# The last two low halves of the first weight in a row, the input quantised ahead of the finished units, and another order of the last loads

## The chip, the cores and the metric

One Trainium2 chip, all eight cores, one program on each. Core n computes batch element n; the cores share no data. The metric is device time in microseconds of the slowest core, from the launch to the end of the program. One core has TensorE (PE in the profile), VectorE (DVE), ScalarE (ACT), GpSimd (POOL) and SyncE (SP), each with its own instruction stream in a fixed order; they meet only at semaphores. SP issues nearly all DMA transfers.

## The reference

```
x: (8, 512, 2048) f32, weight w and w2: (2048, 2048) f32, lora_A: (5, 2048, 32), lora_B: (2048, 32)
y   = x @ w.T + 0.5 * (x @ lora_A[label]) @ lora_B.T        # per batch element
s   = max(|y| over the row, 1e-8) / 127;  yq = int8(round(y / s))
s2  = max(|w2| over the row, 1e-8) / 127; w2q = int8(round(w2 / s2))
out = x + (yq @ w2q.T) * s * s2.T
```

Both quantisations need a whole row: the scale of a row of y is known only when all 16 blocks of 128 columns of y are done, and the scale of an output column needs one row of w2.

## The kernel before

**The first product.** The first weight comes in 16 blocks (k = 0 to 15) of 128 output columns, 1 MB each, through two buffers of w_raw. A block is split into two f16 parts, a high and a low half, so that three f16 products give y in enough bits. For each block from the third on ScalarE takes the sum of absolute values (`w_sum`, line 370), GpSimd takes the maximum of that over the partitions (`w_over_partitions`, 321), VectorE makes a power-of-two factor of it (`w_scales`, 529, three tiny operations), ScalarE writes the high half (`w_high`, 375) and VectorE the low half (`w_low`, 539); `b_high` and `b_low` do the same for the 32-wide LoRA factor. SP may load block k (`load_w`, 263) only after `w_low` and `b_low` of block k-2.

TensorE works in units (`products`, 783): for blocks 0 to 12 one unit is all 512 rows of x, 48 matmuls of 512 columns; blocks 13, 14 and 15 are done as two half units each, of 256 rows: units 13, 14, 15 are the first half of the rows for the three blocks, units 16, 17, 18 the second half. A unit ends with the LoRA product (`lora_up`, 796, line 800). A unit starts when `w_low` of its block is done. ScalarE takes each finished unit out of PSUM (`take_y`, 379: the absolute value, then y itself), VectorE folds it into the running maximum (`y_largest`, 569).

**The scales of y.** When the first three half units are in, TensorE transposes the maxima (`turn_tops(0)`, 820, placed inside unit 16), VectorE makes scale and factor (`half_scales(0)`, 598), TensorE spreads the factor over the partitions (`spread_factors(0)`, 826, inside unit 17), VectorE writes y as int8 (`quantise(0)` and `quantise(1)`, 612, two operations each, one `quantise` for 128 rows), ScalarE turns that into bf16 (`y_to_ints`, 397). The same follows for the second half of the rows, with `turn_tops(1)` inside output unit 0 and `spread_factors(1)` inside output unit 1.

**The second weight.** w2 also comes in 16 blocks j through two buffers. VectorE takes the maximum of a block (`w2_largest`, 579, line 582), GpSimd takes it over the partitions (`w2_over_partitions`, 326), VectorE makes scale, inverse and int8 values (`w2_scales`, 585, lines 588, 590 and 594), ScalarE turns these into bf16 (`round_w2`, 391). SP may load block j (`load_w2`, 268) only after `w2_scales(j-2)`; `w2_scales(j)` waits for `round_w2(j-1)`. In the steady rounds k = 4 to 15 the second weight runs four blocks behind the first.

**The output.** Sixteen output units (`out_unit`, 833), each 16 matmuls of 512 columns: units 0 to 3 are rows 0 to 255 against column groups 0 and 1, units 4 to 7 the other rows against the same groups, units 8 to 11 all rows against group 2, units 12 to 15 all rows against group 3. A column group q needs w2 blocks up to 4q+3. There are four PSUM banks, so unit n (from 4 on) waits until VectorE has read unit n-4. VectorE ends each unit with `finish` (622): line 628 scales it out of PSUM, line 633 adds x, which SP has loaded once more as four tiles of 128 rows (`x_again`, 1 MB each, placed over the f16 x and so loaded only after unit 18). SP stores the result.

The order on each engine is written out by hand at the end of its block. On VectorE, after the last round, the four remaining blocks of w2 (12 to 15), the scales of y, the four `quantise` and the 16 `finish` are interleaved (689 to 714). On SP the loads of w2 blocks 12 to 15 come first, then the wait for unit 18, then the four loads of `x_again`, then the stores (291 to 299).

Of the kernel before, what the change touches and what calls it, by code (L numbers as in the profile page):

```python
# [48 lines left out]
def build_program(nc, T, D, R, L):  # L49
    C = D // P  # L50
    NB = D // P
# [25 lines left out]
    LAG = 4  # L77
# [5 lines left out]
    half_done = [UNITS - split_last, UNITS]  # L83
    out_units = [(q, t) for qs, ts in (((0, 1), (0, 1)), ((0, 1), (2, 3)), ((2,), (0, 1, 2, 3)), ((3,), (0, 1, 2, 3)))
                 for q in qs for t in ts]
# [8 lines left out]
    with ExitStack() as ctx:  # L94
# [157 lines left out]
        @block.sync  # L252
        def _(sp):
            def load_x(n):
                g, h = divmod(n, PIECES // GROUPS)
                sp.dma_start(x_raw[:, piece(n), :], xt[g][:, h * CP:(h + 1) * CP, :]).then_inc(x_loaded[n], DMA)

            def load_w_part(k, g):
                last = P if g == GROUPS - 1 else 0
                cols = slice(g * QUARTER, (g + 1) * QUARTER + last)  # L260
                sp.dma_start(w_raw[:, k, cols], w[k][:, cols]).then_inc(w_part_loaded[k][g], DMA)  # L261

            def load_w(k):
                sp.wait_ge(w_low_ready, w_count(k - RAW_SLOTS))
                sp.wait_ge(b_ready, k - RAW_SLOTS + 1)
                sp.dma_start(w_raw[:, k % RAW_SLOTS, :], w[k]).then_inc(w_loaded[k % RAW_SLOTS], DMA)

            def load_w2(j):
                if j == 0:
                    sp.wait_ge(low_spread, 1)  # L270
                elif j >= RAW_SLOTS:
                    sp.wait_ge(w2_scaled, j - RAW_SLOTS + 1)
                sp.dma_start(w2_raw[:, j % RAW_SLOTS, :, :, :], w2[j]).then_inc(w2_loaded[j % RAW_SLOTS], DMA)

            for g in range(GROUPS):
                load_w_part(0, g)
                load_x(2 * g)
                load_x(2 * g + 1)
                load_w_part(1, g)
                if g == 0:  # L280
                    sp.dma_start(labels[:, :], label).then_inc(label_loaded, DMA)
            load_w(2)
            load_w(3)
            load_w(4)
            load_w2(0)
            load_w2(1)
            load_w(5)
            for k in range(6, NB):
                load_w(k)
                load_w2(k - LAG)  # L290
            for j in range(NB - LAG, NB):
                load_w2(j)
            sp.wait_ge(y_done, UNITS)
            for t in range(NT):
                sp.dma_start(x_again[:, t, :], x[t * P:(t + 1) * P, :]).then_inc(x_again_loaded[t], DMA)
            for n, (q, t) in enumerate(out_units):
                sp.wait_ge(result_ready, n + 1)
                sp.dma_start(out[t * P:(t + 1) * P, q * BANK:(q + 1) * BANK], result[:, n % RESULTS, :]
                             ).then_inc(result_stored[n % RESULTS], DMA)
            for n in range(RESULTS):  # L300
                sp.wait_ge(result_stored[n], DMA * len(range(n, len(out_units), RESULTS)))
# [39 lines left out]
        def _(act):  # L341
# [37 lines left out]
            def take_y(u):  # L379
                k, first, n = units[u]  # L380
                if u >= 2:
                    act.wait_ge(y_tops_ready, u - 1)
                if u < EARLY:
                    act.wait_ge(y_early_taken, u + 1)
                    copy(abs_ps[u % 2][:, 0:n], y[:, k, first:first + n], ACT.Abs).then_inc(y_abs_ready, 1)
                else:
                    act.wait_ge(y_done, u + 1)
                    copy(abs_ps[u % 2][:, 0:n], unit_bank(u), ACT.Abs, scale=w_unscale[:, k:k + 1]).then_inc(y_abs_ready, 1)
                    copy(y[:, k, first:first + n], unit_bank(u), ACT.Copy, scale=w_unscale[:, k:k + 1]).then_inc(y_taken, 1)

            def round_w2(j):
                q, m = divmod(j, PER_Q)
                act.wait_ge(w2_scaled, j + 1)
                copy(w2_ints[:, q, :, m * P:(m + 1) * P].rearrange("p (c l) n -> p c l n", l=2),  # L394
                     w2_bytes[:, :, :, :].rearrange("p c n l -> p c l n"), ACT.Copy).then_inc(w2_rounded, 1)

            def y_to_ints(t, h):
                blocks = slice(h * NB // 2, (h + 1) * NB // 2)
                act.wait_ge(y_bytes_ready, 2 * t + h + 1)
                copy(y_ints[:, blocks, t * P:(t + 1) * P], bytes_at(t)[:, blocks, :], ACT.Copy).then_inc(y_ints_ready, 1)  # L400
# [36 lines left out]
            for k in range(LAG + 1, NB):  # L437
                while taken < done_with[k - SLOTS]:
                    take_y(taken)
                    taken += 1  # L440
                w_high(k)
                b_high(k)
                if k + 1 < NB:
                    w_sum(k + 1)
                round_w2(k - LAG - 1)
            take_y(13)
            take_y(14)
            round_w2(11)
            take_y(15)
            round_w2(12)  # L450
            take_y(16)
            y_to_ints(0, 0)
            y_to_ints(0, 1)
            take_y(17)
            y_to_ints(1, 0)
            y_to_ints(1, 1)
            take_y(18)
            round_w2(13)
            for t in (2, 3):
                y_to_ints(t, 0)  # L460
                y_to_ints(t, 1)
            round_w2(14)
            round_w2(15)

        @block.vector
        def _(dve):
# [62 lines left out]
            def w_scales(k):  # L529
                at = slice(k, k + 1)  # L530
                dve.wait_ge(w_all_ready, k - EARLY + 1)
                step(v.tensor_scalar(w_power[:, at].bitcast(I32), w_all[:, at].bitcast(I32), EXPONENT_BITS, None,
                                     ALU.bitwise_and))
                step.settle()
                step(v.tensor_scalar(w_unscale[:, at], w_power[:, at], W_FLOOR, 1.0 / TOP, ALU.max, ALU.mult))
                step.settle()
                v.reciprocal(w_factor[:, at], w_unscale[:, at]).then_inc(w_factor_ready, 1)  # L537
# [47 lines left out]
            def w2_scales(j):  # L585
                scale = w2_scale[:, j * P:(j + 1) * P]
                dve.wait_ge(w2_top_ready, j + 1)
                step(v.tensor_scalar(scale, scale, EPS, 1.0 / Q_MAX, ALU.max, ALU.mult))  # L588
                step.settle()
                step(v.reciprocal(w2_inverse[:, j % 2, :], scale))  # L590
                step.settle()
                if j > 0:
                    dve.wait_ge(w2_rounded, j)
                v.tensor_tensor(w2_bytes[:, :, :, :], w2_raw[:, j % RAW_SLOTS, :, :, :],  # L594
                                w2_inverse[:, j % 2, :].unsqueeze(1).unsqueeze(3).to_broadcast([P, C // 2, P, 2]), ALU.mult
                                ).then_inc(w2_scaled, 1)
# [78 lines left out]
            take_early(1)  # L675
            take_early(2)
            seen = 0
            for k in range(LAG, NB):
                if k > LAG:
                    w_low(k)  # L680
                    b_low(k)
                while seen < done_with[k - SLOTS]:
                    y_largest(seen)
                    seen += 1
                w2_largest(k - LAG)
                if k + 1 < NB:
                    w_scales(k + 1)
                w2_scales(k - LAG)
            y_largest(13)
            y_largest(14)  # L690
            w2_largest(12)
            y_largest(15)
            w2_scales(12)
            half_scales(0)
            y_largest(16)
            w2_largest(13)
            quantise(0)
            quantise(1)
            y_largest(17)
            w2_scales(13)  # L700
            y_largest(18)
            w2_largest(14)
            half_scales(1)
            finish(0)
            quantise(2)
            quantise(3)
            finish(1)
            finish(2)
            w2_scales(14)
            finish(3)  # L710
            w2_largest(15)
            w2_scales(15)
            for n in range(4, len(out_units)):
                finish(n)

        @block.tensor
        def _(pe):
# [143 lines left out]
            arriving_products(3)  # L861
            lora_up(3)
            for u in range(4, UNITS):
                products(u, {half_done[0]: {6: lambda: turn_tops(0)}, half_done[0] + 1: {6: lambda: spread_factors(0)}}.get(u))
                lora_up(u)
            for n in range(len(out_units)):
                out_unit(n, {0: {12: lambda: turn_tops(1)}, 1: {10: lambda: spread_factors(1)}}.get(n))


# [25 lines left out]
```

## Time and profile before

| | |
|---|---|
| time, median of 3 runs | 277.48 us (276.61 to 277.54) |
| the profiled execution | 276.66 us, of which the span of the slowest core (core 5) is 274.9 us |
| spans of the eight cores | 266.4 to 274.9 us; core 1 273.7 us |
| busy on core 5 | PE 250.2 us (91%), DVE 218.9 (80%), ACT 144.4 (53%), POOL 32.1 (12%) |
| chain that ended last, by engine | DVE 49%, issue 19%, PE 11%, DMA 8%, ACT 4%, POOL 4% |

A timeline row has the start in us from the start of the span, the time taken, the engine, the line, the operation with output and input, and a count; in brackets stands how long the engine was idle before it and what ended the idle time. Rows with a count are several instructions merged. Instructions on one engine overlap a little at their ends, so the step from one start to the next is the better measure of what an instruction costs in a row of them. PE's matmuls are pipelined: a busy PE need not be at its peak.

The granted clock of TensorE is given as a share of 2.4 GHz: 1.00 is 2.4 GHz, 0.50 is 1.2 GHz.

### The profile page before, as it was taken

To read this page: it belongs to the slowest core of one execution; us is meant where nothing else is said; L and a number is where in the kernel's file an instruction comes from. 1 tells how busy PE (TensorE), PEld (TensorE's weight loads), DVE (VectorE), ACT (ScalarE), POOL (GpSimd) and SP (SyncE) were. 2 spreads that over 40 slices of the span, in tenths; PEclk is the share of its full clock that TensorE was granted. 3 is DMA by queue.
4 is the path that set the end of the run, shared out by engine and by line. 5 is a ranking of instruction groups with operands and counts; after the bars stand their busy time and mean duration, and the time that the engine had idled before them with its cause. 6 is when DMAs were issued, how large, how long until landed. Compare 5 with 4: busy or idle time off the path is not lost.

```text
span 274.9 us, 3210 instructions; the slowest of 8 cores (266.4 to 274.9 us)
## 1 busy us (share of the span) xinstructions
PE 250.2 (91%) x1257; PEld 142.4 (52%) x1257; DVE 218.9 (80%) x251; ACT 144.4 (53%) x150; POOL 32.1 (12%) x39
## 2 busy tenths in 40 slices
PE   0599999999999999999999999777999989599992
PEld 0387778764444444444444448656984434234440
DVE  1464798999999999999999999989899199864442
ACT  2696839467386687678679669443363062200000
POOL 0110000012131311212122131111011000100000
PEclk9999999999999999999999999979999999869998
DMA  6997070792434855855765675044402994042222
GB/s 96 309 320 244 7 289 35 224 306 103 163 141 176 277 196 171 303 173 178 279 212 191 229 241 200 30 153 155 143 12 104 296 355 163 0 152 78 79 76 78
DMA packets 9743, 47.66 MB, mean 173 GB/s; under 512 B 1216, under 2 KB 1216, under 8 KB 5376
## 3 DMA queue, kind: packets, MB, share of 16 engines
q1 hardware_dynamic: 9648, 47.19, 50.8%
q0 software_dynamic: 80, 0.26, 0.3%
q8 instruction: 10, 0.16, 0.2%
q14 instruction: 5, 0.04, 0.1%
HBM read 43.25 MB, written 4.19 MB: 173 GB/s over the span
## 4 chain that ended last, share of the span: by engine, by line
DVE 49%; issue 19%; PE 11%; DMA 8%; ACT 4%; POOL 4%; SPq 3%; POOLq 0%; DVEq 0%
DVE w_part L582 11%; PE bank L844 11%; DVE w_halves L541 11%; DMA w_raw<-w 8%; DVE w_inverse L590 5%; DVE w_bytes L594 4%; POOL w_scale L328 4%; DVE y_tops L577 4%; DVE x_halves L522 3%; DVE x_raw L517 2%; DVE y L618 2%; DVE b_stack L493 2%; ACT x_abs L349 1%; DVE w_scale L588 1%; SPq L261 1%
## 5 line engine op out<-in xcount | busy, mean ns | idle before, releaser
L790 PE MATMUL bank<-x_halves,w_halves 128*128 128x512 f16 (+1 forms) x240 | 81.6, 340 | 4.1 <-DVE w_halves L541 4.1
L791 PE MATMUL bank<-x_halves,w_halves 128*128 128x512 f16 (+1 forms) x240 | 81.5, 339 | 0.0
L792 PE MATMUL bank<-x_halves,w_halves 128*128 128x512 f16 (+1 forms) x240 | 81.4, 339 | 0.0
L844 PE MATMUL bank<-w_ints,y_ints 128*128 128x512 bf16 x256 | 59.0, 393 | 4.0 <-DVE result L628 3.1
L844 PEld LDWEIGHTS bank<-w_ints,y_ints 128*128 128x128 bf16 x256 | 25.5, 101 | 36.3 <-issue 5.2
L394 ACT ACTIVATE w_ints<-w_bytes 128x2048 bf16<-128x2048 int8 x16 | 30.4, 1900 | 25.0 <-DVE w_bytes L594 25.0
L377 ACT ACTIVATE w_halves<-w_raw,w_factor 128x2048 f16<-128x2048 f32 x13 | 26.0, 2001 | 24.8 <-DVE w_factor L537 24.8
L594 DVE TENSOR_TENSOR w_bytes<-w_raw,w_inverse 128x2048 int8<-128x2048 f32 x16 | 36.7, 2292 | 0.6
L582 DVE TENSOR_REDUCE w_part<-w_raw 128x128 f32<-128x2048 f32 x16 | 36.4, 2277 | 0.0
L790 PEld LDWEIGHTS bank<-x_halves,w_halves 128*128 128x128 f16 x240 | 23.7, 99 | 24.3 <-issue 6.9
L792 PEld LDWEIGHTS bank<-x_halves,w_halves 128*128 128x128 f16 x240 | 23.7, 99 | 18.4
L791 PEld LDWEIGHTS bank<-x_halves,w_halves 128*128 128x128 f16 x240 | 23.7, 99 | 17.2
L541 DVE SCALAR_TENSOR_TENSOR w_halves<-w_raw,w_factor,w_halves 128x2048 f16<-128x2048 f32 x13 | 30.5, 2345 | 0.0
L323 POOL PARTITION_ALL_REDUCE w_all<-w_top x13 | 18.2, 1400 | 96.2 <-ACT w_ints L372 53.7
L628 DVE SCALAR_TENSOR_TENSOR result<-bank,y_scale,w_scale 128x512 f32<-128x512 f32 x16 | 12.0, 748 | 15.6 <-PE bank L844 15.6
L372 ACT ACTIVATE w_ints<-w_raw 128x2048 bf16<-128x2048 f32 x11 | 21.0, 1909 | 5.7 <-DMA w_raw<-w 5.7
L328 POOL PARTITION_ALL_REDUCE w_scale<-w_part x16 | 11.4, 711 | 93.8 <-DVE w_part L582 93.8
L730 PE MATMUL bank<-early_high,w_early 128*128 128x512 f32 x32 | 11.0, 463 | 9.8 <-ACT early_high L346 9.7
L633 DVE TENSOR_TENSOR result<-result,x_again 128x512 f32<-128x512 f32 x16 | 11.1, 692 | 6.5 <-DMA x_again<-x 5.9
L590 DVE RECIPROCAL w_inverse<-w_scale 128x128 f32<-128x128 f32 x16 | 15.3, 953 | 0.6
L400 ACT ACTIVATE y_ints<-y 128x1024 bf16<-128x1024 int8 x8 | 8.3, 1055 | 14.0 <-DVE y L618 13.7
L353 ACT ACTIVATE x_halves<-x_raw 128x1024 f16<-128x1024 f32 x8 | 8.4, 1053 | 11.8 <-DVE x_raw L517 11.8
(88 smaller groups left out, 273.1 us busy)
## 6 DMA issues: line engine op xcount, KB each, us to landing
w_raw<-w SPq DMA_DIRECT2D x16, 1024.0 KB, 5.0
w_raw<-w SPq DMA_DIRECT2D x14, 1088.0 KB, 6.3
x_raw<-xt SPq DMA_DIRECT2D x8, 512.0 KB, 11.0
x_again<-x SPq DMA_DIRECT2D x4, 1024.0 KB, 14.1
out<-result SPq DMA_DIRECT2D x16, 256.0 KB, 2.0
w_raw<-w SPq DMA_DIRECT2D x6, 256.0 KB, 8.8
w_raw<-w SPq DMA_DIRECT2D x2, 320.0 KB, 17.4
labels<-label SPq DMA_DIRECT2D x1, 0.5 KB, 8.9
```

What stands on the lines that cost most here:

```text
L328: nc.gpsimd.partition_all_reduce(w2_scale[:, j * P:(j + 1) * P], w2_part[:, j % 2, :], P, bass.bass_isa.ReduceOp.max).then_inc(w2_top_read ...
L372: copy(scratch(k), w_block(k).rearrange("p (c n) -> p c n", c=C), ACT.Abs, accum_out=w_top[:, k:k + 1]).then_inc(w_top_ready, 1)
L377: copy(half(k, 0), w_block(k), ACT.Copy, scale=w_factor[:, k:k + 1]).then_inc(w_high_ready, 1)
L394: copy(w2_ints[:, q, :, m * P:(m + 1) * P].rearrange("p (c l) n -> p c l n", l=2), w2_bytes[:, :, :, :].rearrange("p c n l -> p c l n"), A ...
L541: v.scalar_tensor_tensor(out=half(k, 1), in0=w_block(k), scalar=w_factor[:, k:k + 1], in1=half(k, 0), op0=ALU.mult, op1=ALU.subtract).then ...
L582: v.tensor_reduce(w2_part[:, j % 2, :], w2_raw[:, at, :, :, :].rearrange("p c n l -> p n c l"), AX_XY, ALU.max, apply_absolute_value=True) ...
L590: step(v.reciprocal(w2_inverse[:, j % 2, :], scale))
L594: v.tensor_tensor(w2_bytes[:, :, :, :], w2_raw[:, j % RAW_SLOTS, :, :, :], w2_inverse[:, j % 2, :].unsqueeze(1).unsqueeze(3).to_broadcast( ...
L790: mm(bank, wh[:, c, :], x_halves[:, 0, c, cols], start=c == 0, stop=False)
L791: mm(bank, wh[:, c, :], x_halves[:, 1, c, cols], start=False, stop=False)
L792: mm(bank, wl[:, c, :], x_halves[:, 0, c, cols], start=False, stop=False)
L844: last = mm(bank[:, :], y_ints[:, c, t * P:(t + 1) * P], w2_ints[:, q, c, :], start=c == 0, stop=c == C - 1)
```

## The change

Nothing that is computed changes. Six orders do:

- **VectorE, end of the first weight.** The rounds stop after k = 13. Then come `w_scales(15)`, the low halves of blocks 14 and 15 with one `y_largest` after each, and only then `w2_largest(10)` and `w2_scales(10)`. Before, the whole w2 block 10 stood between the two low halves.
- **VectorE, scales of y.** `w2_scales(11)` comes after `half_scales(0)`; `w2_largest(11)` comes before `y_largest(15)`.
- **VectorE, the output.** w2 block 12 up to 15 move back, between the `finish` calls: `quantise(2)` and `quantise(3)` now come before `finish(0)`, and one step of a w2 block stands after every one or two `finish`.
- **ScalarE.** `round_w2(9)` to `round_w2(12)` move back to suit; `round_w2(11)` and earlier ones stand ahead of the first `y_to_ints`, `round_w2(12)` and later ones after the last.
- **TensorE.** `turn_tops(0)` goes from chunk 6 of unit 16 to chunk 9, `spread_factors(0)` from chunk 6 of unit 17 to chunk 2, `spread_factors(1)` from chunk 10 of output unit 1 to chunk 5.
- **SP.** The four loads of `x_again` come right after w2 block 13 and the wait for unit 18; w2 block 14 is loaded after the store of result 1, w2 block 15 after the store of result 3.

```diff
 SP
-            for j in range(NB - LAG, NB):
-                load_w2(j)
+            load_w2(12)
+            load_w2(13)
             sp.wait_ge(y_done, UNITS)
             for t in range(NT):
                 sp.dma_start(x_again[:, t, :], x[t * P:(t + 1) * P, :]).then_inc(x_again_loaded[t], DMA)
             for n, (q, t) in enumerate(out_units):
+                if n == 2:
+                    load_w2(14)
+                elif n == 4:
+                    load_w2(15)
                 sp.wait_ge(result_ready, n + 1)
 ScalarE, in the rounds and behind them
-                round_w2(k - LAG - 1)
+                if k < NB - 2:
+                    round_w2(k - LAG - 1)
+            round_w2(9)
             take_y(13)
             take_y(14)
+            round_w2(10)
+            take_y(15)
+            take_y(16)
             round_w2(11)
-            take_y(15)
-            round_w2(12)
-            take_y(16)
             y_to_ints(0, 0)
             ...
             take_y(18)
-            round_w2(13)
             for t in (2, 3):
                 y_to_ints(t, 0)
                 y_to_ints(t, 1)
+            round_w2(12)
+            round_w2(13)
             round_w2(14)
             round_w2(15)
 VectorE
-            for k in range(LAG, NB):
+            for k in range(LAG, NB - 2):
             ...
-                if k + 1 < NB:
-                    w_scales(k + 1)
+                w_scales(k + 1)
                 w2_scales(k - LAG)
+            w_scales(15)
+            w_low(14)
+            b_low(14)
+            y_largest(11)
+            w_low(15)
+            b_low(15)
+            y_largest(12)
+            w2_largest(10)
+            w2_scales(10)
             y_largest(13)
             y_largest(14)
-            w2_largest(12)
+            w2_largest(11)
             y_largest(15)
-            w2_scales(12)
             half_scales(0)
+            w2_scales(11)
             y_largest(16)
-            w2_largest(13)
             quantise(0)
             quantise(1)
             y_largest(17)
-            w2_scales(13)
+            w2_largest(12)
             y_largest(18)
-            w2_largest(14)
             half_scales(1)
-            finish(0)
             quantise(2)
             quantise(3)
+            finish(0)
             finish(1)
+            w2_scales(12)
+            w2_largest(13)
             finish(2)
+            finish(3)
+            w2_scales(13)
+            finish(4)
+            w2_largest(14)
+            finish(5)
             w2_scales(14)
-            finish(3)
+            finish(6)
             w2_largest(15)
+            finish(7)
             w2_scales(15)
-            for n in range(4, len(out_units)):
+            for n in range(8, len(out_units)):
                 finish(n)
 TensorE
-                products(u, {half_done[0]: {6: lambda: turn_tops(0)}, half_done[0] + 1: {6: lambda: spread_factors(0)}}.get(u))
+                products(u, {half_done[0]: {9: lambda: turn_tops(0)}, half_done[0] + 1: {2: lambda: spread_factors(0)}}.get(u))
-                out_unit(n, {0: {12: lambda: turn_tops(1)}, 1: {10: lambda: spread_factors(1)}}.get(n))
+                out_unit(n, {0: {12: lambda: turn_tops(1)}, 1: {5: lambda: spread_factors(1)}}.get(n))
```

## Rows read from the trace of the kernel before

**Rows 1.** The chain that ended last, core 5: start, us, engine, tile, line.
```profile
...
270.57 0.69 DVE result L633
```

**Rows 2.** Timeline of PE, core 5, half units and output units.
```profile
...
191.34 0.44 PE L823 MATMUL low_ps<-ident,y_tops 128*128 128x128 f32 x2 [1.61 <-DVE y_tops L577]
194.48 0.36 PE L800 MATMUL bank<-low_stack,b_stack 128*128 128x256 f32 x1
...
200.30 0.36 PE L800 MATMUL bank<-low_stack,b_stack 128*128 128x256 f32 x1
205.68 0.36 PE L800 MATMUL bank<-low_stack,b_stack 128*128 128x256 f32 x1
...
208.95 0.44 PE L823 MATMUL low_ps<-ident,y_tops 128*128 128x128 f32 x2
...
212.36 0.71 PE L829 MATMUL spread_ps<-ident,y_factor 128*128 128x128 f32 x4
...
221.96 13.97 PE L844 MATMUL bank<-w_ints,y_ints 128*128 128x512 bf16 x64 [0.90 <-ACT y_ints L400]
239.02 30.72 PE L844 MATMUL bank<-w_ints,y_ints 128*128 128x512 bf16 x128 [3.09 <-DVE result L628]
```

**Rows 3.** Timeline of PE, core 1, the first matmul of unit 15.
```profile
...
181.12 0.37 PE L790 MATMUL bank<-x_halves,w_halves 128*128 128x256 f16 x1 [3.68 <-DVE w_halves L541]
```

**Rows 4.** Timeline of DVE, core 5, end of the last rounds.
```profile
...
173.50 0.14 DVE L532 TENSOR_SCALAR w_power<-w_all 128x1 int32<-128x1 int32 x1
...
177.88 2.35 DVE L541 SCALAR_TENSOR_TENSOR w_halves<-w_raw,w_factor,w_halves 128x2048 f16<-128x2048 f32 x1
...
181.25 2.28 DVE L582 TENSOR_REDUCE w_part<-w_raw 128x128 f32<-128x2048 f32 x1
184.36 0.23 DVE L588 TENSOR_SCALAR w_scale<-w_scale 128x128 f32<-128x128 f32 x1 [0.84 <-POOL w_scale L328]
...
187.82 0.95 DVE L577 TENSOR_TENSOR y_tops<-abs_ps,y_tops 128x256 f32<-128x256 f32 x2
...
190.88 0.41 DVE L577 TENSOR_TENSOR y_tops<-abs_ps,y_tops 128x256 f32<-128x256 f32 x1
```

**Rows 5.** Timeline of DVE, core 5, scales of y, quantising and finishing.
```profile
...
195.25 0.42 DVE L601 TENSOR_REDUCE y_top<-low_ps 128x2 f32<-128x256 f32 x1
...
218.90 0.69 DVE L633 TENSOR_TENSOR result<-result,x_again 128x512 f32<-128x512 f32 x1 [5.93 <-DMA x_again<-x]
219.51 4.61 DVE L618 TENSOR_TENSOR y<-y,spread_ps 128x1024 int8<-128x1024 f32 x4
224.04 0.75 DVE L628 SCALAR_TENSOR_TENSOR result<-bank,y_scale,w_scale 128x512 f32<-128x512 f32 x1
...
225.43 0.74 DVE L628 SCALAR_TENSOR_TENSOR result<-bank,y_scale,w_scale 128x512 f32<-128x512 f32 x1
```

**Rows 6.** Timeline of ACT, core 1, the sum of block 15.
```profile
...
168.75 1.91 ACT L372 ACTIVATE w_ints<-w_raw 128x2048 bf16<-128x2048 f32 x1 [1.59 <-DMA w_raw<-w]
```

**Rows 7.** Timeline of POOL, core 1, the maximum of block 15.
```profile
...
170.84 0.40 POOL L323 PARTITION_ALL_REDUCE w_all<-w_top  x1 [5.65 <-ACT w_ints L372]
```

**Rows 8.** Timeline of POOL, core 5, the maximum of block 15.
```profile
...
169.16 1.33 POOL L323 PARTITION_ALL_REDUCE w_all<-w_top  x1 [4.72 <-ACT w_ints L372]
```

**Rows 9.** Timeline of ACT, core 5, the last rounding of w2.
```profile
...
238.33 1.91 ACT L394 ACTIVATE w_ints<-w_bytes 128x2048 bf16<-128x2048 int8 x1 [6.04 <-DVE w_bytes L594]
```

**Rows 10.** Stretch of core 5 behind a PE wait; third number from the end is PEclk.
```profile
...
180.40:184.40 4.00, 4.00 (x23) 2.93 (x24) 3.13 (x4) 1.07 (x3) 0.71 (x1) 0.61 0.45 186
```

**Rows 11.** The same stretch of core 0, seven us long.
```profile
...
177.80:184.80 7.00, 7.00 (x40) 5.13 (x41) 6.06 (x6) 1.09 (x3) 0.71 (x1) 0.61 0.24 101
```

**Rows 12.** Timeline of PE, core 7, output units behind a wait.
```profile
...
235.91 14.42 PE L844 MATMUL bank<-w_ints,y_ints 128*128 128x512 bf16 x66 [1.94 <-DVE result L628]
```

**Rows 13.** The tile x_again, core 5.
```profile
...
DMA to landing us min/median/max: 9.8/14.1/15.9
```

**Rows 14.** DMA issues of the page: KB each, median us to landing.
```profile
...
w_raw<-w SPq DMA_DIRECT2D x16, 1024.0 KB, 5.0
```

## The prediction

> **What bounds the kernel now.** First the spans of the cores: core 5 ends last (274.9 us of the 276.66 us that the profiled execution took, so 1.76 us lie outside the span). Then the chain of waits: its end is the last output matmuls, one `finish` and a store, which ends 3.64 us after VectorE's last operation (270.57 + 0.69 [rows 1] to 274.9). Before that the chain is VectorE nearly throughout. The timeline of PE [rows 2, 3] shows where TensorE pays for it: 3.68 us ahead of unit 15 (`w_low(15)` is late; 3.67 us on core 5), 1.61 us ahead of `turn_tops(0)`, 0.90 us ahead of output unit 4, and 3.09 us ahead of output unit 8, whose bank is free only when `finish(4)` has run, behind w2 block 15 on VectorE. The timeline of VectorE [rows 5] shows 5.93 us in which it only waits for x tile 0, with two `quantise` and all of the finishing queued behind. The last 128 matmuls take 30.72 us where 64 at full clock take 13.97 us (0.216 us each): the clock fell in the 3.09 us wait, worth 2.9 us more.
>
> The changed part begins in the last round but two, and after it VectorE is nearly without a gap; so I follow one chain from its first new operation, `w_scales(15)`, whose start I call S, to the end.
>
> **Where S is.** `w_scales(15)` needs the maximum of block 15, and now VectorE has nothing else queued ahead of it: `w_low(14)`, and with it TensorE's unit 14, wait behind. The load's issue does not change (it waits for `b_low(13)`, as before). Core 1 is the latest core here: the sum begins at 168.75 us after a wait for the load [rows 6], the maximum is there at 170.84 + 0.40 = 171.24 [rows 7]. VectorE is free at 168.69 us there, when `w_low(14)` starts today, so it idles about 2.5 us; on the eight cores this wait comes to between 0.8 and 3.0 us. I take S = 171.2 us on core 1.
>
> On core 5 the same maximum took 1.33 us [rows 8] while `w_low(14)` was running, on core 1 0.40 us as it began near that operation's end. The Trainium skill (SBUF — State Buffer, "Who interferes with whom") says that a VectorE operation with two SBUF inputs and a GpSimd operation that reads SBUF exclude each other for a whole instruction; the trace agrees. By that rule the maximum takes 0.4 us on every core, as VectorE is idle then; without it core 5 would start 1 us later, still ahead of core 1, so the sum is the same.
>
> **The sum from S.** Steps are from core 5, where operations cost the same as on core 1.
>
> 1. To the maximum of unit 15: `w_scales` three tiny operations, the first 0.14 [rows 4], with gaps 0.56 (estimate); two times `w_low`, `b_low`, `y_largest` at 3.37 (177.88 to 181.25); `w2_largest(10)` with GpSimd's answer 3.11 (to 184.36); `w2_scales(10)` 3.46 (to 187.82); two `y_largest`, `w2_largest(11)`, `y_largest(15)` 3.47 (187.82 to 190.88 + 0.41). S + 17.3.
> 2. TensorE: unit 14 starts 0.14 after `w_low(14)`, at S + 3.05. Unit 13 ended on core 1 at 181.12 - 3.68 - 5.38 = 172.06 [rows 2, 3], so TensorE waits 2.2 us where it did not before; by the same sum 2.6 and 2.7 us on cores 2 and 6. In exchange unit 15 follows without a wait. Units at 5.38 bring chunk 9 of unit 16 to S + 17.1, so `turn_tops(0)` waits 0.3 us. From there 3.14 us to the end of unit 16 today (191.34 to 194.48), less nine matmuls of 0.11 now that it stands later: 2.16; unit 17 with `spread_factors(0)` 5.82, unit 18 5.38 [rows 2]. Last LoRA product at S + 30.75. Beside this VectorE does `half_scales(0)` (0.42 [rows 5] and four tiny operations, 1.25), `w2_scales(11)`, two `quantise` (4.53) and `w2_largest(12)`, until S + 30: it is in time for `y_largest(18)` at S + 31.7.
> 3. `turn_tops(1)` 3.27 later (205.68 to 208.95), `spread_factors(1)` five chunks earlier than today: 212.36 - 205.68 - 1.08 = 5.60, and 0.71 for itself; `half_scales(1)` fits between. `quantise(2)` starts at S + 37.05.
> 4. From here VectorE has no gap: two `quantise` 4.53 (219.51 to 224.04), eight `finish` at 1.39 (224.04 to 225.43) 11.1, four `w2_scales` 13.84, three `w2_largest` at 2.2 (the row's 2.28 less overlap) 6.6. `w2_scales(15)` ends at S + 73.15.
> 5. `round_w2(15)` 1.91 [rows 9] and 0.1 on each side: S + 75.2. TensorE would be ready for output unit 12 at S + 73.8 (15.4 us from unit 18's LoRA product through output units 0 to 3, 205.68 to 221.96 - 0.90, then eight at 3.46), so it waits 1.35 us. Four units 13.97 [rows 2], last `finish` 1.48, store 3.64 [rows 1]: S + 94.3.
>
> That is 171.2 + 94.3 = 265.5 us of span, 267.3 us of time, if TensorE's clock stays up.
>
> **What is costed at nothing, and its cover.** The x tiles: SP issues them at S + 31.2 and `finish(0)` needs tile 0 at S + 42.4, so 11.2 us of cover; today the quickest of the four landed after 9.8 us [rows 13], with w2 block 15 in the queue ahead of it. The 5.9 us wait goes; past 11.2 us each us costs one. Moving x on SP puts w2 block 14 behind the store of result 1 and `w2_scales(12)`: issued at S + 47.8, needed at S + 57.6; block 15 issued at S + 56.2, needed at S + 66.05. Landing takes 5.0 us [rows 14], so about 4.7 us are spare. The stores queued behind those two loads are late by up to 4 us, which matters to nobody, as there are eight result buffers. The PSUM banks: output unit 8 needs `finish(4)`, read out at S + 56.95, and is due at S + 60; units 10 and 11 have 1.5 and 1.3 us to spare. The new places of `round_w2` leave each block converted before VectorE needs the buffer.
>
> **The clock.** A wait of TensorE can bring its granted clock from 1.00 (2.4 GHz) to 0.50 (1.2 GHz) here. Of the eight waits of 3.7 us (ahead of unit 15) seven did, of five between 3.08 and 3.14 us four, of those of 1.94 us and less none; behind the 1.94 us on core 7 66 matmuls took 14.42 us, 0.218 each [rows 12]. So the 1.35 us ahead of output unit 12 should cost no clock. The 2.2 to 2.7 us ahead of unit 14 lie between: nothing at one end; at the other the loss on these same half units, (1 - 0.61) x 4 = 1.6 us on core 5 [rows 10] up to (1 - 0.61) x 7 = 2.7 us on core 0 [rows 11], less 0.3 us that `turn_tops(0)` waits anyway. Core 1's wait is nearer to the 1.94 us row, but three late cores end within 0.6 us of each other and one drop among them is enough. I take one of the smaller size: +1.2 us. 267.3 + 1.2 = **268.5 us**; without it 267.3, with the larger size 269.7.
>
> A cross-check from TensorE's side: waits removed 3.67 + 1.61 + 0.90 + 3.09 = 9.3, low clock removed 1.6 + 2.9 = 4.5, new 2.2 + 0.3 + 1.35 + 1.2 = 5.05, and core 1 begins 0.7 us later than core 5: net 8.05, against 276.66 - 268.5 = 8.2. The median of the runs shown, 277.48, is 0.8 us above the profiled execution; I leave this in the range.
>
> **Rivals.**
> - *Clock stays up on all late cores:* 267.3 us. The 1.94 us row speaks for it, the waits of over 3 us against. 0.22.
> - *Low clock twice,* also ahead of output unit 12, if that wait comes out above 2 us: 1.6 to 2.9 more, 270 to 271.5 us. Against it, 1.35 us is well within the waits without a drop. 0.12.
> - *GpSimd and `finish` collide.* In w2 blocks 14 and 15 one `finish` stands between `w2_largest` and `w2_scales`, and its line 633 reads two SBUF tiles. If GpSimd's maximum starts only after that addition has begun, it ends 0.7 us after it, and VectorE waits 0.7 us twice: 269.9 us. Against it: GpSimd starts within 0.2 us, while line 628, which reads PSUM, still runs. The rule cited above decides which of the two goes first. 0.06.
> - *Block 15 lands late and the change does not do what it says:* `w_scales(15)` at the head of VectorE's queue waits, and two low halves in a row come no sooner than one did. Each us past core 1's 2.5 us wait costs one; at 5 us, 271 us. 0.05.
> - *Slower than before:* x tile 0 lands late. It heads the whole last stretch of VectorE, and w2 blocks 14 and 15 are issued only behind results 1 and 3. With the median landing, 14.1 us, the time is 268.5 + 2.9 = 271.4 us; it decides against the change once the tile takes over 20 us, and at 22 us gives 279.3 us. The latest of the four took 15.9 us [rows 13]. 0.05 for late at all, 0.02 of it for slower.
>
> The forecast itself has 0.50. **Range** 266.0 to 272.5 us: below it an earlier S by more than a us, above it two mishaps. With 0.5% as the least that can be told from no change: faster 0.95, same 0.02, slower 0.03.
>
> **What would show it.** In the changed trace: no wait ahead of unit 15 but one of 1.3 to 2.7 us ahead of unit 14; `w_scales(15)` after an idle time of VectorE that the maximum of block 15 ends; no wait of line 633 for x; VectorE without a gap from `quantise(2)` to `w2_scales(15)`; TensorE's wait of over a us ahead of output unit 12, ended by line 394, and none ahead of unit 8. A wait of line 633, of line 582 for a load, or of output unit 4 to 11 would make it wrong.

## The result, and the profile after

The changed kernel took **267.62 us** (median of four executions, 266.75 to 269.71), the kernel before beside it on the same chip 277.51 us (four executions, 276.61 to 277.86). The ratio is 0.967, with a 95% interval of 0.963 to 0.971: 9.9 us faster. The forecast was 268.5 us in a range of 266.0 to 272.5.

The profiled execution is the longest of the four, 269.71 us; its slowest core is core 5 with a span of 267.9 us, so 1.81 us lie outside. From the page of the changed kernel (busy us and share; the chain by engine; groups with busy time, mean ns, idle time and what ended it):

```profile
PE 246.5 (92%) x1257; PEld 141.8 (53%) x1257; DVE 218.6 (82%) x251; ACT 144.6 (54%) x150; POOL 21.9 (8%) x39
...
DVE 47%; PE 18%; DMA 12%; issue 12%; SPq 4%; ACT 3%; POOL 3%; DVEq 0%
...
L812 PE MATMUL bank<-x_halves,w_halves 128*128 128x512 f16 (+1 forms) x240 | 81.8, 341 | 3.9 <-DVE w_halves L549 3.9
...
L866 PE MATMUL bank<-w_ints,y_ints 128*128 128x512 bf16 x256 | 55.9, 380 | 1.5 <-DVE result L636 1.5
...
L327 POOL PARTITION_ALL_REDUCE w_all<-w_top x13 | 7.8, 600 | 110.6 <-ACT w_ints L376 67.7
```

VectorE does the same 218.6 us of work (218.9 before), and its share of the chain is hardly changed; what went is idle time. The output matmuls wait 1.5 us in all, where in the kernel before they waited 0.90 and 3.09 us [rows 2], and the first product's waits come to 3.9 us in all.

The timeline of VectorE on core 5 of the changed kernel:

```profile
172.93 0.15 DVE L540 TENSOR_SCALAR w_power<-w_all 128x1 int32<-128x1 int32 x1 [3.33 <-POOL w_all L327]
173.38 2.33 DVE L549 SCALAR_TENSOR_TENSOR w_halves<-w_raw,w_factor,w_halves 128x2048 f16<-128x2048 f32 x1
...
176.74 2.34 DVE L549 SCALAR_TENSOR_TENSOR w_halves<-w_raw,w_factor,w_halves 128x2048 f16<-128x2048 f32 x1
...
189.73 0.41 DVE L585 TENSOR_TENSOR y_tops<-abs_ps,y_tops 128x256 f32<-128x256 f32 x1
...
205.79 0.43 DVE L585 TENSOR_TENSOR y_tops<-abs_ps,y_tops 128x256 f32<-128x256 f32 x1 [1.77 <-ACT abs_ps L392]
...
208.29 0.42 DVE L609 TENSOR_REDUCE y_top<-low_ps 128x2 f32<-128x256 f32 x1 [2.08 <-PE low_ps L845]
...
210.68 4.62 DVE L626 TENSOR_TENSOR y<-y,spread_ps 128x1024 int8<-128x1024 f32 x4 [1.17 <-PE spread_ps L851]
215.21 0.75 DVE L636 SCALAR_TENSOR_TENSOR result<-bank,y_scale,w_scale 128x512 f32<-128x512 f32 x1
215.99 0.69 DVE L641 TENSOR_TENSOR result<-result,x_again 128x512 f32<-128x512 f32 x1
...
244.49 2.29 DVE L602 TENSOR_TENSOR w_bytes<-w_raw,w_inverse 128x2048 int8<-128x2048 f32 x1
246.70 0.75 DVE L636 SCALAR_TENSOR_TENSOR result<-bank,y_scale,w_scale 128x512 f32<-128x512 f32 x1
```

The two low halves (line 549) now stand 3.36 us apart, with an idle time of 3.33 us ahead of `w_scales(15)` (line 540) that the maximum of block 15 ends. The addition of x (line 641, at 215.99) has no bracket: the 5.93 us wait of [rows 5] is gone. From 210.68 to 246.70 nothing is idle.

The timeline of TensorE on the same core:

```profile
175.86 0.27 PE L812 MATMUL bank<-x_halves,w_halves 128*128 128x256 f16 x1 [2.97 <-DVE w_halves L549]
...
204.85 0.36 PE L822 MATMUL bank<-low_stack,b_stack 128*128 128x256 f32 x1
...
207.87 0.38 PE L845 MATMUL low_ps<-ident,y_tops 128*128 128x128 f32 x2
...
210.03 0.61 PE L851 MATMUL spread_ps<-ident,y_factor 128*128 128x128 f32 x4
...
248.82 13.97 PE L866 MATMUL bank<-w_ints,y_ints 128*128 128x512 bf16 x64 [1.49 <-DVE result L636]
```

Two waits are left in the changed stretch: 2.97 us ahead of unit 14 and 1.49 us ahead of output unit 12. The second did not cost clock: 64 matmuls take 13.97 us, as at full clock before [rows 2]. The first did. The stretch of 4 us behind it, on core 5 and, for comparison, on core 0, whose wait was 2.10 us (first row core 5, second row core 0; third number from the end: the granted clock):

```profile
175.90:179.90 4.00, 4.00 (x22) 2.95 (x23) 3.91 (x5) 2.42 (x3) 0.00 (x0) 0.57 0.00 0
...
172.40:176.40 4.00, 3.98 (x37) 3.59 (x38) 3.91 (x5) 2.47 (x3) 0.00 (x0) 1.00 0.00 0
```

In these 4 us the one core does 22 matmuls and the other 37. A mean of 0.57 means that most of the stretch ran at the lower of the two levels, 1.2 GHz.

### The profile page after: what moved, and what is told of

Same layout as the page of the kernel before. It is cut to its first block, busy times and chain, and to the rows that moved or that the text cites. A ratio compares the mean times of both kernels' runs of the same rounds, so it can differ in the third digit from the quotient of the medians.

```text
span 267.9 us, 3210 instructions; the slowest of 8 cores (262.5 to 267.9 us)
## 1 busy us (share of the span) xinstructions
PE 246.5 (92%) x1257; PEld 141.8 (53%) x1257; DVE 218.6 (82%) x251; ACT 144.6 (54%) x150; POOL 21.9 (8%) x39
## 4 chain that ended last, share of the span: by engine, by line
DVE 47%; PE 18%; DMA 12%; issue 12%; SPq 4%; ACT 3%; POOL 3%; DVEq 0%
DVE w_halves L549 10%; DVE w_part L590 10%; PE bank L866 7%; DMA x_raw<-xt 7%; DMA w_raw<-w 6%; DVE w_inverse L598 5%; PE bank L812 4%; PE bank L814 3%; PE bank L813 3%; DVE x_halves L530 3%; DVE result L636 3%; DVE w_bytes L602 3%; POOL w_scale L332 2%; DVE y_tops L585 2%; DVE x_raw L525 2%
## 5 line engine op out<-in xcount | busy, mean ns | idle before, releaser
L866 PE MATMUL bank<-w_ints,y_ints 128*128 128x512 bf16 x256 | 55.9, 380 | 1.5 <-DVE result L636 1.5
L866 PEld LDWEIGHTS bank<-w_ints,y_ints 128*128 128x128 bf16 x256 | 24.9, 98 | 31.3 <-issue 2.0
L327 POOL PARTITION_ALL_REDUCE w_all<-w_top x13 | 7.8, 600 | 110.6 <-ACT w_ints L376 67.7
L480 DVE TENSOR_TENSOR early_low<-x_raw,early_high 128x1024 fp32r<-128x1024 f32 x8 | 9.8, 1225 | 7.6 <-ACT early_high L350 7.5
L392 ACT ACTIVATE abs_ps<-bank,w_unscale 128x512 f32<-128x512 f32 (+1 forms) x16 | 9.0, 563 | 11.7 <-PE bank L822 11.7
```

What stands on the lines that cost most here:

```text
L866: last = mm(bank[:, :], y_ints[:, c, t * P:(t + 1) * P], w2_ints[:, q, c, :], start=c == 0, stop=c == C - 1)
```

## The experiments

Theory: the time is one chain on VectorE, from block 15's maximum to the last conversion of w2; the front (two low halves in a row) shortens its first part, the tail (quantise ahead of `finish`, x early) its second, and what is left are the two waits of TensorE. Rivals: the gain is the x wait alone; the front is worth nothing, as the same operations only change places; the waits left are covered by other cores. All times below are medians, each ratio against the kernel before on the same chip (276.65 us for the first four, 276.70 for the others, so that times of the two groups can be set against each other).

**The changed kernel again.**

> The changed kernel once more, as the neighbour of the three that run beside it. From four runs so far: 266.8 to 269.7 us, 0.967 of the kernel before.

Measured: 267.18 us (266.65 to 270.1), ratio 0.966 (0.962 to 0.971). The experiments are set against this figure. The late core is again core 5 in the profiled execution, with 266.3 us.

**The front alone.** The kernel before, with the two low halves in a row: the places of TensorE's inserts, the tail and SP's order are those of before, and w2 blocks 10 and 11 follow whole (`round_w2(9)` and `round_w2(10)` on ScalarE move back to suit). This is not quite the front of the changed kernel, which does `w2_scales(11)` only behind `half_scales(0)`.

```
 VectorE, kernel before
-            for k in range(LAG, NB):
+            for k in range(LAG, NB - 2):
             ...
+            w_scales(15)
+            w_low(14)
+            b_low(14)
+            y_largest(11)
+            w_low(15)
+            b_low(15)
+            y_largest(12)
+            w2_largest(10)
+            w2_scales(10)
+            w2_largest(11)
+            w2_scales(11)
             y_largest(13)
```

> The kernel before with the new order at the end of the first weight only: w_scales(15), both low halves in a row, then w2 blocks 10 and 11 whole, then the old order with the old TensorE places and the old loads. My theory: this alone makes it slower, because w2 blocks 10 and 11 still stand ahead of the maxima of the half units. y_largest(15) comes at S + 23.9 us, with S after an idle time of VectorE of 2 to 3 us, so 2 to 3 us later than before, and turn_tops(0) makes TensorE wait some 8 us: 279.5 to 282 us, 1.007 to 1.017 of before. Rival, that the removed wait of 3.7 us ahead of unit 15 is itself a gain: about 274 us, 0.987.

Measured: 280.26 us (278.18 to 280.89), ratio 1.011 (1.006 to 1.016): slower than before. Timeline of PE, core 5 of this kernel:

```profile
195.12 0.69 PE L836 MATMUL low_ps<-ident,y_tops 128*128 128x128 f32 x2 [7.71 <-DVE y_tops L580]
```

and of VectorE, core 0:

```profile
223.08 0.69 DVE L636 TENSOR_TENSOR result<-result,x_again 128x512 f32<-128x512 f32 x1 [6.65 <-DMA x_again<-x]
```

TensorE gets to the middle of unit 16 earlier, but the maxima do not: VectorE still does both w2 blocks ahead of the last of them, and now idles ahead of `w_scales(15)` besides (1.88 us on core 5, nothing before [rows 4]). So `turn_tops(0)` waits 7.71 us where it waited 1.61 [rows 2], the clock falls in that wait on all eight cores, and the x wait is as long as ever.

**The tail alone.** The changed kernel with the rounds of before (to k = 15, a whole w2 block between the low halves, and w2 block 11 ahead of the maxima of units 13 to 15; ScalarE's `round_w2` goes back to suit). The tail here includes the new places of TensorE's inserts.

```
 VectorE, changed kernel
-            for k in range(LAG, NB - 2):
+            for k in range(LAG, NB):
             ...
-            w_scales(15)
-            w_low(14)
             ...
-            w2_largest(11)
             y_largest(15)
             half_scales(0)
-            w2_scales(11)
```

> The changed kernel with the old rounds to k = 15, so the low halves of blocks 14 and 15 stand apart again and w2 blocks 10 and 11 are done in their rounds; all the rest is new. My theory: the wait of 3.7 us ahead of unit 15 and its low clock stay, nothing else comes back: last LoRA product at 203.8 us on core 5 of the profile before, to which 63.5 us are added to the end of the span, 0.7 us for the latest core and 1.8 us outside: 269.8 us (269 to 271), 0.972 of before. Rival, that the two low halves in a row carry a third or more of the gain: 271.5 us or more.

Measured: 270.78 us (269.85 to 271.13), ratio 0.977 (0.973 to 0.980). TensorE pays ahead of unit 15 what it paid before [rows 3]; PE, core 1:

```profile
181.47 0.37 PE L798 MATMUL bank<-x_halves,w_halves 128*128 128x256 f16 x1 [3.66 <-DVE w_halves L545]
```

The tail by itself is worth 5.9 us, the front in its company 3.6 us (270.78 to 267.18), though the two low halves in a row cost 3.6 us in the old order. So the whole tail is over half of the gain and not all of it, the rival "x wait alone" falls, and the parts can't be added. The 3.6 us in company belong to the low halves and the later w2 block 11 together; the runs do not take these two apart. The time lies within the 269 to 271 us expected and below the 271.5 us that the rival named, but by its share, 3.6 of 9.5 us, the front carries more than the third that the rival spoke of.

**TensorE's inserts at their old places.** The changed kernel with `turn_tops(0)`, `spread_factors(0)` and `spread_factors(1)` back at chunks 6, 6 and 10.

```
 TensorE, changed kernel
-    {half_done[0]: {9: lambda: turn_tops(0)}, half_done[0] + 1: {2: lambda: spread_factors(0)}}
+    {half_done[0]: {6: lambda: turn_tops(0)}, half_done[0] + 1: {6: lambda: spread_factors(0)}}
             ...
-    {0: {12: lambda: turn_tops(1)}, 1: {5: lambda: spread_factors(1)}}
+    {0: {12: lambda: turn_tops(1)}, 1: {10: lambda: spread_factors(1)}}
```

> The changed kernel with turn_tops(0), spread_factors(0) and spread_factors(1) back at chunks 6, 6 and 10. My theory: turn_tops(0) then waits for y_largest(15) with three more chunks of unit 16 still to do (up to 1.0 us later), and spread_factors(1) lets quantise(2) start 1.1 us later, all on the path: 1.1 to 2.1 us more than the changed kernel, about 269.2 us. Rival, that these places are covered by VectorE's other work: no difference.

Measured: 270.95 us (270.43 to 271.62), ratio 0.978 (0.975 to 0.981): 3.8 us more than the changed kernel. Timeline of PE, core 5:

```profile
186.29 0.44 PE L845 MATMUL low_ps<-ident,y_tops 128*128 128x128 f32 x2 [1.14 <-DVE y_tops L585]
...
245.68 15.66 PE L866 MATMUL bank<-w_ints,y_ints 128*128 128x512 bf16 x64 [2.53 <-DVE result L636]
```

and of VectorE:

```profile
207.54 4.62 DVE L626 TENSOR_TENSOR y<-y,spread_ps 128x1024 int8<-128x1024 f32 x4 [2.25 <-PE spread_ps L851]
```

On core 0, where the clock stayed up in both kernels, `quantise(2)` starts 38.51 us after `w_scales(15)` here and 205.94 - 169.48 = 36.46 in the changed kernel: 2.05 us on the path, as expected. The rest, 1.7 us, was not expected: the wait ahead of output unit 12 grew from 1.49 to 2.53 us, the clock fell in it on seven cores of eight, and the last 64 matmuls took 15.66 instead of 13.97 us.

**The scale of block 15 later.** The changed kernel, so that `w_low(14)` doesn't wait for block 15's maximum; the maximum of w2 block 10 fills the place in which the second low half would have waited.

```
 VectorE, changed kernel
-            w_scales(15)
             w_low(14)
             b_low(14)
             y_largest(11)
+            w_scales(15)
+            w2_largest(10)
             w_low(15)
             b_low(15)
             y_largest(12)
-            w2_largest(10)
             w2_scales(10)
```

> The changed kernel with w_scales(15) moved from ahead of w_low(14) to behind y_largest(11), and w2_largest(10) put ahead of w_low(15), where it covers the high half of block 15. My theory: VectorE's idle time for the maximum of block 15 and TensorE's wait ahead of unit 14 (2.0 to 3.0 us on the late cores) go, and with the wait the low clock behind it (1.3 us where it fell): 2.3 to 3.5 us less, 264 to 265.5 us, 0.954 of before. Unit 15 has 0.3 us to spare. Rival, that another wait further on takes over (turn_tops, x, the last rounding): no more than 0.5 us less.

Measured: 265.30 us (264.05 to 266.55), ratio 0.958 (0.955 to 0.962). Timeline of VectorE, core 2:

```profile
168.10 2.35 DVE L549 SCALAR_TENSOR_TENSOR w_halves<-w_raw,w_factor,w_halves 128x2048 f16<-128x2048 f32 x1
...
171.47 0.14 DVE L540 TENSOR_SCALAR w_power<-w_all 128x1 int32<-128x1 int32 x1
...
171.91 2.27 DVE L590 TENSOR_REDUCE w_part<-w_raw 128x128 f32<-128x2048 f32 x1
174.09 2.34 DVE L549 SCALAR_TENSOR_TENSOR w_halves<-w_raw,w_factor,w_halves 128x2048 f16<-128x2048 f32 x1
```

No bracket stands on line 540 any more, and no core's TensorE waits ahead of unit 14. The 1.5 us ahead of output unit 12 stay. The time is within the 264 to 265.5 us expected; the gain on the changed kernel, 1.9 us, is less than the 2.3 to 3.5 expected.

**The gap ahead of `half_scales(1)` filled.** The changed kernel, with `w2_largest(13)` in the 2.08 us in which VectorE waited for `turn_tops(1)`.

```
 VectorE, changed kernel
             y_largest(18)
+            w2_largest(13)
             half_scales(1)
             ...
             w2_scales(12)
-            w2_largest(13)
             finish(2)
```

> The changed kernel with w2_largest(13) moved from behind w2_scales(12) to between y_largest(18) and half_scales(1), where VectorE idles 2.08 us. My theory: half_scales(1) comes 0.1 us later, w2_scales(15) about 2 us earlier, and TensorE's wait of 1.49 us ahead of output unit 12 goes: 1.4 us less, about 266.2 us, 0.962 of before. Rival, that the end is held by the last loads of w2 or by the banks: no difference.

Measured: 266.26 us (264.16 to 267.31), ratio 0.961 (0.957 to 0.964), 0.9 us below the changed kernel where 1.4 us were expected; the interval is too wide to part it from the changed kernel's by the time alone. The trace parts them: the wait ahead of output unit 12 is on no core any more, while the one ahead of unit 14 is as it was (PE, core 5):

```profile
174.58 0.37 PE L812 MATMUL bank<-x_halves,w_halves 128*128 128x256 f16 x1 [2.72 <-DVE w_halves L549]
```

**Both.** The two edits together.

> Both moves together: w_scales(15) late and w2_largest(13) in the gap. My theory: the two gains lie on one chain one after the other and add up, 3.7 to 5 us less than the changed kernel: 262.6 to 264 us, 0.949 of before, and TensorE is then without a wait of more than 0.5 us from unit 13 to the end. Rival, that they hide each other: no better than the better of the two.

Measured: **263.04 us** (262.29 to 264.01), ratio 0.951 (0.948 to 0.954), 4.1 us below the 267.18 us of the changed kernel: faster than both kernels of this case, and within the 3.7 to 5 us expected. It is more than the 1.9 and 0.9 us that the two edits gave alone; the executions with the filled gap alone spread over 3.2 us, and the runs leave open how much of the rest is noise. Its page and VectorE's timeline on core 5:

```profile
PE 244.4 (94%) x1257; PEld 141.1 (54%) x1257; DVE 218.5 (84%) x251; ACT 144.3 (55%) x150; POOL 31.1 (12%) x39
...
PE 67%; DVE 12%; DMA 10%; ACT 4%; SPq 3%; issue 1%; POOL 1%; DVEq 0%
```

```profile
200.36 2.27 DVE L590 TENSOR_REDUCE w_part<-w_raw 128x128 f32<-128x2048 f32 x1
202.55 0.41 DVE L609 TENSOR_REDUCE y_top<-low_ps 128x2 f32<-128x256 f32 x1
```

`half_scales(1)` (line 609) follows the inserted maximum without a gap. TensorE has no wait of 0.3 us or more from unit 13 to the end, and is busy 94% of the span. The chain that ended last (second line) now runs over TensorE for 67% of the span and over VectorE for 12%, where VectorE had 47% in the changed kernel: what bounds the kernel has moved to TensorE.

**x in reverse order.** The changed kernel with the four x tiles issued last to first, so that the tile that `finish(0)` needs lands last of the four.

```
 SP, changed kernel
-            for t in range(NT):
+            for t in reversed(range(NT)):
                 sp.dma_start(x_again[:, t, :], ...)
```

> The changed kernel with the four tiles of x issued in the order 3, 2, 1, 0, so tile 0, which finish(0) needs first, lands last. It measures the cover of the rival that would have made the change slower. My theory: tile 0 lands when tile 3 does in the changed kernel, 15.7 us behind an issue 2.9 us after the first on core 5 (12.7 and 1.8 us on core 0), 3.8 to 7.8 us after finish(0) wants it, and each us costs one: line 641 waits 4 to 8 us, 271.5 to 275.5 us. Rival, that the last stretch has slack for a late x: 268 us.

Measured: 273.94 us (273.32 to 275.16), ratio 0.990 (0.986 to 0.994). VectorE and then PE on the slowest core, core 4:

```profile
218.69 0.69 DVE L641 TENSOR_TENSOR result<-result,x_again 128x512 f32<-128x512 f32 x1 [3.40 <-DMA x_again<-x]
```

```profile
251.52 15.66 PE L866 MATMUL bank<-w_ints,y_ints 128*128 128x512 bf16 x64 [2.54 <-DVE result L636]
```

The time came out as expected, its parts did not. The wait for x was 2.15 to 5.94 us on the eight cores, on four of them under the 4 to 8 expected. The expectation had the last tile issued 2.9 us after the first on core 5 and 1.8 us on core 0; in the trace of the changed kernel it is about 1.3 us on both (205.2 to 206.6 us and 200.5 to 201.8 us). Against the profiled execution of the changed kernel (274.2 against 269.71 us) the slowest core's 4.5 us are these: `w_scales(15)` 0.67 us earlier; from `quantise(2)` to the start of the last line 602 37.17 instead of 33.81 us, so 3.36 us for a wait of 3.40; and 1.69 us since the clock fell in the 2.54 us wait ahead of output unit 12. These three make 4.4. So a microsecond of wait for x costs one, and a stall of VectorE there costs clock on top.

Not tried was SP's order of before under VectorE's new order. Block 14 of w2 would then be queued ahead of the x tiles; its load waits for `w2_scales(12)`, which now stands behind `finish(0)`, which needs x: each would wait for the other. The old order of VectorE under the new order of SP would stop too: `w2_largest(14)` stands ahead of `finish(0)` there, and its load would come only behind the store of result 1. So the early x and the moved w2 blocks are not taken apart here.

## Why the prediction was right, and where it was not

Right were the sign, the size and the mechanism: one chain from `w_scales(15)`, called S, with the two waits left where the text put them. Two terms of the sum were mis-sized, S and step 3. By its steps, on the profile shown above:

- **S, mis-sized.** The prediction took 171.2 us, on core 1, with 2.5 us of idle time, and 0.8 to 3.0 us on the eight cores. On the slowest core it was 172.93 us, after 3.33 us. The cores' idle times were 1.75 to 3.33 us. In the profiled execution of before core 1 was the latest here; in this one it was core 5, whose sum waited 2.45 us for the load (ACT, core 5):

```profile
170.45 1.91 ACT L376 ACTIVATE w_ints<-w_raw 128x2048 bf16<-128x2048 f32 x1 [2.45 <-DMA w_raw<-w]
```

  Of the 1.7 us by which S came late, 0.8 us are the rival "block 15 lands late" in a small dose, idle time past the 2.5 us. The other 0.9 us stand ahead of the wait: VectorE was free only at 172.93 - 3.33 = 169.60 us, where the prediction took core 1's 168.69. In the next profiled execution of the same kernel S on core 5 was 171.28 us after 2.70 us of idle time, so it differs from run to run.
- **Step 1**, to the maximum of unit 15: forecast S + 17.3, measured 189.73 + 0.41 - 172.93 = 17.21.
- **Step 2 and the clock.** The last LoRA product was to come at S + 30.75, and 1.2 us later with one drop of the clock. On core 0, where the clock stayed up, it came at 200.11 - 169.48 = 30.63. On core 5, where it fell, at 204.85 - 172.93 = 31.92. The drop's price, 1.29 us, is close to the forecast's 1.2. The waits ahead of unit 14 were 1.38 to 2.97 us, and the clock fell on four cores of eight.
- **Step 3, over-sized by 0.5 us.** From the LoRA product to `quantise(2)` the sum had 37.05 - 30.75 = 6.3 us, core 0 shows 205.94 - 200.11 = 5.83, core 5 the same. The steps were read off the kernel before, 3.27 us to `turn_tops(1)` and 212.36 - 208.95 = 3.41 us from there to `spread_factors(1)` [rows 2]. Neither row has a bracket, yet both operations waited: VectorE's maximum of unit 18 ended there only 0.05 us before the one, the factor only 0.05 us before the other. In the changed kernel `turn_tops(1)` comes 207.87 - 204.85 = 3.02 us after the LoRA product and `spread_factors(1)` 5.18 us after it, where the sum had 3.27 and 5.60. So a row without a bracket can still be one that waited.
- **Step 4**: forecast 36.1 us without a gap, measured 246.70 - 210.68 = 36.02. No wait of output unit 4 to 11, none for the loads of blocks 14 and 15.
- **Step 5**: forecast wait 1.35 us ahead of output unit 12, measured 1.49. The name beside it, line 636, is not what ended it: that operation was over at 246.70 + 0.75 = 247.45, while the conversion below ended at 248.72, 0.1 us before the matmuls (ACT, core 5):

```profile
246.81 1.91 ACT L398 ACTIVATE w_ints<-w_bytes 128x2048 bf16<-128x2048 int8 x1 [6.51 <-DVE w_bytes L602]
```

  The experiment that fills the gap shows the same: once VectorE's chain ends 2 us earlier the wait is gone. From 246.70 to the end of the span it is 21.2 us, as forecast.
- **The x tiles.** They landed 6.8 to 15.7 us after issue (core 5), in the order of issue, so tile 0 came with 4 us to spare and the others before their turn. The rival with late x did not occur; the reversed order shows what it costs and that it stays below the time before even with the last tile in front.

```profile
DMA to landing us min/median/max: 6.8/12.1/15.7
```

- **GpSimd beside `finish`.** The collision did not occur: the maxima of w2 in that stretch took 0.70 us each and VectorE did not wait for them. The other half of that argument did: with VectorE idle, block 15's maximum took 0.35 us on core 5, where it had taken 1.33 us beside `w_low(14)` [rows 8] (POOL, core 5):

```profile
172.54 0.35 POOL L327 PARTITION_ALL_REDUCE w_all<-w_top  x1 [6.52 <-ACT w_ints L376]
```

  In the experiment with the later scale the maximum of w2 block 10 starts beside `w_low(15)`, and there it takes 2.74 us on all eight cores, against 0.71 us in the changed kernel. The Trainium skill (SBUF — State Buffer, "Who interferes with whom") has VectorE operations with two SBUF inputs and GpSimd operations that read SBUF shut each other out for a whole instruction; these rows agree. The sum over the 13 maxima of the first weight is no measure of the change: on core 5 it went from 18.2 to 7.8 us, but it was 9.9 us on core 1 of the kernel before and 14.8 us on core 3 of the changed one.

So in the profiled execution the errors were S +1.7, step 3 -0.5, and the rest under 0.1: 172.93 + 94.97 + 1.81 = 269.71 us against 268.5. The next profiled execution of the changed kernel bears the chain out: its clock fell on core 5 too, and its S of 171.28 us with the same 94.97 and 1.81 gives 268.06 us, the time that was measured.

The other executions have no trace, so their S and their drops are not shown. Their mean granted clocks suggest that the sum's two cases both occurred. In the profiled execution the cores with a drop had means of 0.988 to 0.993, those without 0.995 to 0.997; at 268.3 us one of the two slowest cores has 0.988, at 266.93 and 266.75 us no core is below 0.994. The forecast took one drop of the clock on a late core as the rule, and lies 0.9 us above the median. The rival "clock stays up on all late cores" (267.3 us, 0.22) is nearer, 0.3 us below it. That the point came so near is luck in part: S varies by more than a us between executions, and in the profiled one its error and that of step 3 had opposite signs.

## What to carry to other kernels

Follow the engine that has no gap, from the first operation that the change touches to the end, and price the other engines only where they wait for it or it for them; the largest error then is where the chain starts, which depends on loads and on which core is late. When an operation that waits for another engine is pulled to the head of a queue, ask what stands behind it: here `w_low(14)` did, and putting the waiting operation one place later gave 1.9 us. What a reorder gives can hang on what stands around it: the two low halves in a row cost 3.6 us with the old order behind them, and together with the later w2 block 11 they gained 3.6 us beside the new tail.

## What the runs showed of the hardware

- The same wait of TensorE sometimes brings the granted clock to 0.50 (1.2 GHz) and sometimes not. Waits in the ten profiled executions (before, after and the eight experiments) from 166 us on, over all cores: of 76 between 1.0 and 1.96 us none did, of 8 between 2.0 and 2.33 us three, of 28 between 2.5 and 3.0 us 20, of 8 between 3.05 and 3.41 us seven, of 16 at 3.65 to 3.69 us 15, of eight between 6.0 and 7.7 us all. A drop cost 1.3 to 1.7 us in most places, and more where the clock stayed down longer: 30.72 - 2 x 13.97 = 2.8 us behind the 3.09 us wait of the kernel before [rows 2]. The prediction's bracket held, but cutting a wait of 2.5 us to 1.5 us is worth the microsecond and the drop besides.
- Four tiles of 1 MB issued together land one after another, in the order of issue: on core 0, which issued them at 200.5 us, after 4.8 to 12.7 us, on core 5, which issued them at 205.25 us, after 6.8 to 15.7 us.
